# A fused embedding, pairwise-bilinear and MLP kernel: ten and five product slots, and eight tiles with other orders, shares and places

## The edit

Transposed products get ten slots in place of eight, and row-wise products five in place of six. Tiles 1, 2 and 3, which shared one schedule, get one each; tiles 4 to 6 share another one, close to that of tile 3. All eight schedules have other unit orders, ScalarE shares, fold places, layer places and emptying places. ScalarE's shares add up to 151, 154 and 162 pairs in tiles 1 to 3 (174 before), to 152 in tiles 4 to 6 (159) and to 136 in tile 7 (157). GpSimd's list has 0, 1 and 4 units in tiles 1 to 3 (none before), 4 in tiles 4 to 6 (6 before) and 8 in tile 7 (7). The embeddings of tiles 1 and 2 are transposed at other places, and GpSimd issues six gathers ahead of its adds in place of eight. The work on TensorE is the same.

```diff
@@ -17,8 +17,8 @@
 UNIT_PAIRS = 2 * SIDE_PAIRS
 X_SLOTS = 3
 Y_SLOTS = 3
-R_SLOTS = 6
-T_SLOTS = 8
+R_SLOTS = 5
+T_SLOTS = 10
 GATHER_DUOS = 2
 GATHERS = DUOS // GATHER_DUOS
 TURN_COLS = ROWS // 2
@@ -84,14 +84,16 @@
 APT, SPT = len(ACROSS), len(SUMMED)
 GROUPS = APT // 2
 
-FIRST = {'kinds': None, 'within': 16, 'act': [3, 9, 16, 7, 6, 13, 16, 12, 0, 12, 16, 12, 14, 16, 1, 0, 7], 'pool': (), 'folds': ((16, 2), (20, 1), (26, 1), (30, 3)), 'z': 2, 'at': {}, 'ahead': {'x': 4.5, 'h': 0, 'l1': 3.0, 'l2': 6.25, 'l3': 2.0, 'fold': 4.0, 'x0': 2.25, 'x1': 4.75}}
-EARLY = {'kinds': 'STSTSSTTSTTSSSTSTTSSSTTTTSTSSSS', 'within': 10, 'act': [12, 12, 13, 16, 7, 3, 14, 11, 8, 10, 12, 10, 14, 9, 0, 14, 9], 'pool': (), 'folds': ((6, 1), (11, 1), (20, 1), (30, 4)), 'z': 2, 'at': {'h': 7, 'l1a': 13, 'l1b': 16, 'l2': 24}, 'ahead': {'x': 3.5, 'h': 3.75, 'l1': 0.25, 'l2': 1.5, 'l3': 4.25, 'fold': 0.5, 'x0': 3.25, 'x1': 1.25}}
-LATER = {'kinds': 'STTSTTTSSSSSTTSSSSSTTTSSTTSTSTS', 'within': 1, 'act': [16, 16, 16, 16, 0, 1, 4, 7, 6, 11, 14, 11, 16, 7, 0, 3, 15], 'pool': (4, 5, 8, 9, 13, 14), 'folds': ((7, 1), (10, 1), (24, 1), (30, 4)), 'z': 3, 'at': {'h': 10, 'l1a': 13, 'l1b': 17, 'l2': 21}, 'ahead': {'x': 2.0, 'h': 6.5, 'l1': 2.25, 'l2': 1.75, 'l3': 2.0, 'fold': 5.5, 'x0': 6.5, 'x1': 1.75}}
-FINAL = {'kinds': 'TSTSSTTTSSSSSTTSSSSTSTTSTTSTSTS', 'within': 2, 'act': [12, 16, 13, 3, 4, 8, 10, 16, 2, 0, 16, 16, 16, 16, 5, 1, 3], 'pool': (3, 4, 5, 6, 8, 9, 14), 'folds': ((7, 1), (10, 1), (26, 1), (30, 4)), 'z': 0, 'at': {'h': 10, 'l1a': 13, 'l1b': 17, 'l2': 21}, 'ahead': {'x': 6.25, 'h': 5.75, 'l1': 4.25, 'l2': 0, 'l3': 3.0, 'fold': 5.0, 'x0': 6.75, 'x1': 1.25}}
-SCHEDULES = [FIRST] + [EARLY] * 3 + [LATER] * 3 + [FINAL]
-X_AT = {1: (0, 1, 6, 13), 2: (-11, -6, 6, 13), 3: (-6, 0)}
+FIRST = {'kinds': None, 'within': 16, 'act': [2, 2, 9, 11, 15, 16, 7, 12, 2, 14, 14, 7, 0, 15, 2, 11, 13], 'pool': (), 'folds': ((16, 2), (21, 1), (27, 2), (29, 2)), 'z': 3, 'at': {}, 'ahead': {'x': 3.5, 'h': 2.75, 'l1': 0, 'l2': 5.25, 'l3': 0, 'fold': 3.5, 'x0': 1.0, 'x1': 6.5}}
+SECOND = {'kinds': 'STSTSSTSTTSSTSSSSTTTSSSTTSTTSTS', 'within': 11, 'act': [6, 14, 6, 11, 12, 2, 10, 5, 8, 14, 4, 4, 15, 8, 15, 1, 16], 'pool': (), 'folds': ((7, 1), (24, 2), (27, 1), (30, 3)), 'z': 1, 'at': {'h': 8, 'l1a': 9, 'l1b': 13, 'l2': 19}, 'ahead': {'x': 4.75, 'h': 4.25, 'l1': 0.75, 'l2': 0.25, 'l3': 7, 'fold': 1.75, 'x0': 6.5, 'x1': 6.75}}
+THIRD = {'kinds': 'TTTSTTSTTTTSSSSSSTSTSSSSSSTTSTS', 'within': 5, 'act': [16, 8, 6, 9, 16, 3, 0, 16, 2, 15, 13, 12, 14, 0, 7, 1, 16], 'pool': (13,), 'folds': ((4, 1), (24, 2), (29, 1), (30, 3)), 'z': 2, 'at': {'h': 10, 'l1a': 16, 'l1b': 18, 'l2': 21}, 'ahead': {'x': 3.25, 'h': 3.75, 'l1': 1.5, 'l2': 1.5, 'l3': 5.0, 'fold': 0, 'x0': 3.5, 'x1': 4.75}}
+FOURTH = {'kinds': 'TSSTSTTSSTTSSTSSSTTSTTTSSTSSSTS', 'within': 2, 'act': [16, 16, 2, 9, 5, 5, 16, 12, 16, 9, 6, 5, 16, 2, 16, 0, 11], 'pool': (2, 4, 11, 13), 'folds': ((7, 1), (23, 1), (27, 2), (30, 3)), 'z': 1, 'at': {'h': 7, 'l1a': 10, 'l1b': 14, 'l2': 19}, 'ahead': {'x': 3.25, 'h': 5.5, 'l1': 2.25, 'l2': 3.75, 'l3': 4.5, 'fold': 0.75, 'x0': 2.25, 'x1': 1.25}}
+LATER = {'kinds': 'TSSTSTTSSTTSSTSSSTTSTTTSSTSSSTS', 'within': 1, 'act': [16, 13, 1, 10, 6, 7, 14, 13, 16, 6, 3, 4, 16, 2, 15, 0, 10], 'pool': (2, 4, 11, 13), 'folds': ((7, 1), (23, 1), (27, 2), (30, 3)), 'z': 1, 'at': {'h': 7, 'l1a': 11, 'l1b': 15, 'l2': 19}, 'ahead': {'x': 3.25, 'h': 5.25, 'l1': 1.25, 'l2': 4.75, 'l3': 3.25, 'fold': 0, 'x0': 2.75, 'x1': 2.5}}
+FINAL = {'kinds': 'STTTTTTSSSSSSSSTTTTSSSTSTSTTSSS', 'within': 10, 'act': [16, 9, 14, 2, 10, 14, 16, 5, 7, 4, 1, 11, 9, 4, 2, 10, 2], 'pool': (1, 3, 7, 8, 9, 11, 12, 14), 'folds': ((6, 1), (10, 1), (26, 3), (30, 2)), 'z': 3, 'at': {'h': 10, 'l1a': 14, 'l1b': 17, 'l2': 23}, 'ahead': {'x': 0.75, 'h': 5.75, 'l1': 4.75, 'l2': 7, 'l3': 0.25, 'fold': 0.5, 'x0': 3.75, 'x1': 1.25}}
+SCHEDULES = [FIRST, SECOND, THIRD, FOURTH] + [LATER] * 3 + [FINAL]
+X_AT = {1: (-6, -1, 6, 14), 2: (-9, -4, -1, 7), 3: (-1, 0)}
 POOL_LAG = 3
-POOL_GATHERS = 8
+POOL_GATHERS = 6
 
 
 def mixed(kinds, within_at):
```

## The computation

```python
# 1024 samples, 32 features of 64, all f32
e = jnp.stack([tbl_f[ids[:, f]] for f in range(32)], axis=1)
z = jnp.sum(e, axis=-1)                                     # 32 columns
outer = jnp.einsum('bpd,pde,bpe->bp', e[:, II], kernels, e[:, JJ])   # 496 pairs
h = jnp.concatenate([z, outer, dense_ctx], axis=1)          # 544 columns
h = jnp.maximum(h @ W_top1 + b_top1, 0.0)                   # 512
h = jnp.maximum(h @ W_top2 + b_top2, 0.0)                   # 256
y = h @ W_top3                                              # 1
```

## Baseline

| what | before |
| --- | --- |
| time, median of 3 (lowest to highest) | 411.26 us (410.38 to 412.08) |
| the profiled execution, its span | 412.07 us, 410.2 us |
| PE busy | 380.9 us, 93% |
| VectorE busy | 342.7 us, 84% |
| ScalarE busy | 349.2 us, 85% |
| GpSimd busy | 267.7 us, 65% |
| PE in the chain that ended last | 78% |
| ScalarE / VectorE / GpSimd in that chain | 5% / 5% / 5% |

### Profiler output for the unedited kernel

The page is one execution under the profiler, slowest core; times in us unless marked ns, Lnnn a source line. Parts: engine busy times, 40 slices in busy tenths (PEclk is TensorE's granted clock), DMA queues, the critical chain, the costliest instruction groups (busy, mean ns, idle before and its releaser), DMA issues.

```text
span 410.2 us, 13250 instructions
## 1 busy us (share of the span) xinstructions
PE 380.9 (93%) x4685; PEld 286.1 (70%) x4685; DVE 342.7 (84%) x363; ACT 349.2 (85%) x2715; POOL 267.7 (65%) x287
## 2 busy tenths in 40 slices
PE   0387998999998999999999999999999999999997
PEld 0155766678866787568868787767778787677766
DVE  0158998988999889997889999899989999888982
ACT  0257996998899988999979998889899998899982
POOL 5777777777777777777776587778777875022000
PEclk9999899999999999999999999999999999999999
DMA  4576841111111111111111011111111530000000
GB/s 103 155 253 181 302 145 30 28 28 27 29 31 28 28 27 30 29 28 28 29 30 28 13 25 24 25 29 22 28 21 29 21 28 18 4 2 0 2 2 2
DMA packets 15061, 19.41 MB, mean 47 GB/s; under 512 B 7954, under 2 KB 7955, under 8 KB 14868
## 3 DMA queue, kind: packets, MB, share of 16 engines
q0 software_dynamic: 8192, 8.40, 11.8%
q1 hardware_dynamic: 6804, 10.17, 7.5%
HBM read 18.55 MB, written 0.00 MB: 45 GB/s over the span
## 4 chain that ended last, share of the span: by engine, by line
PE 78%; POOL 5%; ACT 5%; DVE 5%; issue 4%; DMA 2%; DVEq 0%
PE y L545 27%; PE y L533 22%; PE acc L565 11%; PE bank L583 8%; POOL x L474 5%; ACT prod L795 4%; PE bank L590 3%; DVE prod L751 2%; PE acc L576 2%; PE y L514 2%; DVE prod_t L730 1%; DMA x<-in_tbl_dram,ids_sb 1%; DVE h_in L711 1%; PE y L583 1%; PE bank L597 1%
## 5 line engine op out<-in xcount | busy, mean ns | idle before, releaser
L795 ACT ACTIVATE prod<-prod 128x64 f32<-128x64 f32 x1316 | 314.3, 242 | 4.8 <-DVE prod L751 4.8
L474 POOL DMA_INDIRECT x<-in_tbl_dram,ids_sb x256 | 242.3, 946 | 77.1 <-issue 73.5
L795 ACT ACTIVATION_READ_ACCUMULATOR prod<-prod 128x1 f32 x1316 | 247.8, 188 | 0.0
L751 DVE TENSOR_TENSOR prod<-y,x 128x1024 f32<-128x1024 f32 x112 | 133.9, 1217 | 38.9 <-PE y L545 38.4
L545 PE MATMUL y<-k_sb,xt 64*128 64x512 f32 (+3 forms) x1088 | 150.8, 409 | 3.7 <-ACT xt L808 2.1
L730 DVE TENSOR_TENSOR prod_t<-y,xt 128x1024 f32<-128x1024 f32 x112 | 134.8, 1217 | 15.0 <-PE y L533 14.6
L533 PEld LDWEIGHTS y<-xt,k_sb 64*128 64x128 f32 x1792 | 111.3, 190 | 25.5 <-issue 11.0
L533 PE MATMUL y<-xt,k_sb 64*128 64x128 f32 x1792 | 120.3, 279 | 3.9 <-ACT xt L808 1.6
L545 PEld LDWEIGHTS y<-k_sb,xt 64*128 64x128 f32 x1088 | 81.7, 191 | 34.8 <-issue 15.9
L711 DVE TENSOR_REDUCE h_in<-prod 128x2 f32<-128x128 f32 (+14 forms) x108 | 61.6, 583 | 0.1
L457 POOL TENSOR_TENSOR prod<-prod 128x512 f32<-128x512 f32 (+10 forms) x25 | 24.7, 987 | 48.3 <-DVE prod L751 47.0
(11 more groups left out here) (43 smaller groups left out, 62.9 us busy)
## 6 DMA issues: line engine op xcount, KB each, us to landing
k_sb<-in_L_rec_kernels_dram SPq DMA_DIRECT2D x10, 512.0 KB, 4.1
x<-in_tbl_dram,ids_sb POOLq DMA_INDIRECT x256, 2.4
k_sb<-in_L_rec_kernels_dram SPq DMA_DIRECT2D x11, 256.0 KB, 3.1
w<-in_W_top_dram SPq DMA_DIRECT2D x1, 1280.0 KB
w<-in_W_top_dram SPq DMA_DIRECT2D x1, 512.0 KB
ids_sb<-in_ids_dram SPq DMA_DIRECT2D x1, 128.0 KB, 2.4
h_in<-in_dense_ctx_dram SPq DMA_DIRECT2D x8, 8.0 KB, 2.2
out_dram<-y_col SPq DMA_DIRECT2D x7, 0.5 KB
```

The source lines that it names most:

```text
L474: nc.gpsimd.indirect_dma_start(x[:, t % X_SLOTS, f * DIM:(f + 1) * DIM], None, tables[f], bass.IndirectOffsetOnAxis(ap=ids_sb[:, t, f:f + ...
L751: done = nc.vector.tensor_tensor(made.rearrange("b (n c) -> b n c", n=times), ys[:, :].rearrange("b (n c) -> b n c", n=times), other.to_br ...
L795: done = nc.scalar.activation(cols, cols, ACT.Copy, accum_out=h_in[:, t % 2, at:at + 1])
```

## Measured

Change in run time: +2.2%.

The changed kernel took 421.12 us (median of 4 runs, 418.49 to 422.32), the kernel before 411.10 us in the same comparison: a ratio of 1.0222, 95% interval 1.0182 to 1.0262. It is 2.2% slower. The profiled execution took 418.49 us, with a span of 416.7 us (before: 412.07 and 410.2).

What follows compares the result with a forecast made beforehand. TensorE was taken to bound the kernel wherever fed, with late ScalarE sums holding tiles up to the third above it; -4.5 - 1 + 1 - 0.5 = -5 us, trimmed a little for returning waits, gave 407.0 us, range 403.0 to 411.2.

Steps and rivals of the forecast that it cites:

- Tiles 1 to 3, expected 1.5 us shorter each: Tiles 1 to 3: moving 23, 20 and 12 pairs from ScalarE to VectorE brings each near 46.4 us, 4.5 us gained.
- Earlier transposes: Tiles 1 and 2: transposing embeddings earlier removes part of PE's 3.2 us wait for them, 1 us gained.
- More changes of unit kind: Tiles 4 to 6: going from 7 to 9 T runs costs up to 0.4 us each, 1 us lost.
- The 0.5 us expected back in the last tile: Last tile: going from 9 to 5 T runs gains 0.5 us.
- The strongest way to the other side: Six tiles: VectorE, with more reductions, fewer GpSimd adds and five slots, falls 1 us behind PE in each; ends at 412.5 us.

## Review

### Why the prediction was wrong

The prediction was 407.0 us with 403.0 to 411.2; the kernel took 421.1, and went the other way. Two steps failed. The sum put the end behind the last multiply and the stores of results at nothing, and they cost 3.5 and 2.2 us in the profiled execution. And it took ScalarE's busy time for the bound of tiles 1 to 3, which gave 1.0 us in place of 4.5. Tiles are counted from 0 below; the third and the sixth tile of the prediction are tiles 3 and 6 (the seventh).

**The main cause.** In the profiled spans (410.2 us before, 416.7 after) 6.4 us were lost in two places, while tiles 0 to 5 and the last tile up to its last multiply came out even within 0.2 us. First, the stretch behind the last multiply grew from 9.6 to 13.1 us: 1.9 us because reductions of the first 256 sums stood behind the last multiply in VectorE's order, and 1.6 us because TensorE, after it had waited for them, ran at 1.2 GHz. With the old schedule of the last tile alone put back the stretch was 9.6 us again and the kernel took 416.7 us, 1.1% above the kernel before. Putting back only the order of the last three units, and giving GpSimd's last unit to VectorE, did not do it: the transposition of those sums then came in time, but the last fold waited 2.2 us ahead of the last multiply, and the kernel took 423.5 us. Second, the seventh tile grew from 45.9 to 48.7 us, 2.2 us of it by a stall (2.9 us of VectorE, shorter ones of TensorE and ScalarE) that comes with a burst of four small stores of results. With the stores spread over the tiles it took 46.6 us and the kernel 416.9 us; with the stores left out 46.5 us. With both edits (old last tile, spread stores) the kernel took 415.1 us, 1.03% above the kernel before in place of 2.22%. So the two places carry a little more than half of the timed loss. The edits took off 1.1 and 0.9 points alone and 1.2 together, and part of the gain with the stores spread was luck: TensorE kept its clock at the end, worth 1.6 us, behind the same wait of 2.4 us.

**How the stores meet the engines.** The stores were in the kernel before too, four in a row at 319.6 to 322.8 us, and cost nothing there: its seventh tile took 45.9 us. In the changed kernel the sums of the sixth tile are transposed three units earlier (`'h': 7` in place of 10), which releases the last load of dense inputs and with it the stores, so the burst came at 316.6 to 318.4 us, and two instruction loads began at 318.2 and 319.1 us, each 3.0 us long; before, the nearest one had begun as the first store was issued (319.7 us) and took 1.3 us, and the next came at 331.7 us. Both bursts slow the other transfers: between 316 and 328 us the packets of the gathers take 49.0% of the 16 DMA engines in the changed kernel and 42.5% in the kernel before, for 242 and 209 packets, but 11.8% for 247 packets with the stores left out (an estimate from these shares: 0.39, 0.39 and 0.09 us each). What the two traces differ in there is whether instruction loads fall into the burst's wake. In the seven traces with such stores every instruction load of over 1.7 us after 90 us began within 9 us behind a store, and with the stores of tiles 0 to 6 left out there was none. That stores cause the stall is shown by the runs; that the slow loads are what links them is argued. For it speaks that in the stall TensorE took 1.93 us for 16 matmuls that took 1.06 us without the stores, and ScalarE idled 0.8 us, both without waiting for an instruction that the profile names. Against it speaks that both loads had ended at 322.1 us, 1.8 us before VectorE's stall began. And a slow load is not enough: the kernel before had two of 2.6 us at 348.9 and 349.6 us, and its tile 6 still took 45.9 us; with the stores spread, loads of 2.5 to 2.8 us in tiles 2 to 4 left these tiles as they were. No run moved the burst alone. The Trainium skill (Runtime: NRT & Kernel Launch, section Instruction fetch mechanics) says that an engine's instructions are refilled in blocks of 16 KiB over DMA while the current one runs, and that this is mostly hidden. The profile agrees on the block for one queue (37 loads with 0.61 MB together, 16.5 KB each) and not for the other, where the measurement decides (27 loads with 0.22 MB, 8 KB each). Most loads stay hidden here too; whether two of them did not in the stall is what stays argued. The stores are rows of 4 bytes; by the Trainium skill (DMA: Bandwidth & Descriptors, section Specifications) a transfer below 512 B makes the DMA engine read, modify and write. No run here varied their size.

**Tiles 1 to 3, expected 1.5 us shorter each (4.5 in all).** Measured +1.2, -0.4 and -1.8 us, 1.0 in all. The step that failed read ScalarE's 45.5 busy us as the bound that had to be lifted. In tile 1 ScalarE's busy time fell from 45.1 to 40.7 us and the tile grew: TensorE's waits went from 1.1 us (0.7 of them for ScalarE) to 2.6 us, all for VectorE. Giving 21 pairs back to ScalarE left the tile at 49.7 us, and turned part of those waits into waits for ScalarE. So there was no more than about 1 us of such waits to be won in this tile, and the next engine stood close behind. Tile 3, with a new unit order and 12 pairs less, did gain. The five and ten slots alone left tile 1 at 48.5 us in the old schedules. Which of order, places and, in the new order, slots made it longer was not separated and stays open.

**Earlier transposes, 1 us.** PE's waits for the copied embeddings went from 3.7 to 3.4 us over the whole span, so this term was about 0.3 us.

**More changes of unit kind, 1 us lost in tiles 4 to 6.** Measured +1.6 us (0.64, 0.32 and, in the run without stores, 0.62): the right sign and more than the size, though no run isolated it from the shares. The 0.5 us expected back in the last tile did not come (+0.2).

**The strongest way to the other side** was VectorE, 1 us behind in each of six tiles. VectorE did come into the chain (5% to 7%), but only tile 1 lost that much. Five slots (with ten for transposed products) did no harm in the old schedules: 411.7 us, ratio 0.9995.

**What was not priced at all.** The sum treated the end as a fixed cost. The order of the last three units (S S S in place of S T S) and GpSimd's last unit decide whether the first 256 sums are reduced before or behind the last multiply, and both stand in the diff; what the end costs depends on the rest of the last tile too, as putting back these alone showed. The stores stood in no term either, though the earlier transposition of the sums (`'h': 7`) moves them.

**The clock.** TensorE's granted clock fell to 1.2 GHz at 404.8 us in the changed kernel, and at 401.9 us in the run without stores, each time within the last 0.6 us of PE's wait of 2.4 us for VectorE or just behind it; it fell at 79.0 us in the run with both edits, in a stretch in which PE idles in pieces. Two comparisons give its price: 1.6 us in tile 1 (51.3 against 49.7) and 1.6 us behind the last multiply (13.1 against 11.4; 12.8 without the stores, where it fell too). The Trainium skill (TensorE: Matmul & The Clock Gate, section What's actually happening) says that the gate goes by how busy the array has been recently. The runs agree in that these falls came behind idle time, but the run with spread stores had the same wait of 2.4 us at the end and kept its clock, and the changed kernel had the same waits of 0.4, 0.7 and 0.9 us ahead of 79 us as the run with both edits and kept it there. The four timed runs of the changed kernel had mean clocks of 0.988 to 0.996 and took longer the lower it was; the profiled one, at 0.996, was the fastest.

**What stays open.** With both edits the kernel is still 4.1 us above the kernel before when timed, while its profiled span was only 2.3 us above, 1.6 of them half clock. Two of its executions at full clock took 416.5 and 416.8 us against 414.0 for a third, so there is a loss that one profile does not show.

### What to carry to other kernels

When a chain of waits names an engine and two more are almost as busy, price a relief by what the next one allows, not by what the first one sheds. Before believing a gain in the steady state, write out each engine's order behind the last unit: here the longer end cost 3.5 us, and three tiles of tuning gave 1.0. Keep small stores of results out of bursts, and compare where they fall in both traces: the same four stores cost nothing before, and 2.2 us when they came 3 us earlier and two instruction loads fell behind them.

### What the runs showed of the hardware

- Most tile times repeat to within 0.1 us from run to run (46.09 us for tile 3 in all six runs with its new schedule), as long as the clock and the stores leave them alone. That makes them a better instrument than the total, which spreads over 1.5 to 5 us.
- Within 9 us behind small stores, most instruction loads took 1.7 to 3.5 us in place of 0.3 to 1.5 us, and the gathers' packets about four times as long. The stall of VectorE (2.9 us) began 5 to 6 us behind the start of the slow loads, at the same multiply in three runs (4.2 us in the longest).
- A wait of 2.4 us of TensorE can cost 1.4 to 1.6 us more by the half clock that follows it, or nothing: in three traces with that wait the clock fell in two.
